# A new order of the first pair's start in a fused attention and feed-forward kernel, with k's first low halves on GpSimd

**Profile.** The page is one execution under the profiler, slowest core; times in us unless marked ns, Lnnn a source line. Parts: engine busy times, 40 slices in busy tenths (PEclk is TensorE's granted clock), DMA queues, the critical chain, the costliest instruction groups (busy, mean ns, idle before and its releaser), DMA issues.

```text
span 863.8 us, 13017 instructions
## 1 busy us (share of the span) xinstructions
PE 835.6 (97%) x3945; PEld 502.8 (58%) x3945; DVE 708.5 (82%) x1637; ACT 386.7 (45%) x568; POOL 501.0 (58%) x474
## 2 busy tenths in 40 slices
PE   4798999999999999999999999999999999999996
PEld 3555555566556565656655665555656655555554
DVE  6877989777887889878887789878787699877987
ACT  3543443445444444444544444344444434444763
POOL 5755557654567456665466555764556654675651
PEclk9999999999999999999999999999999999999995
DMA  3213361233303342152303334043210434102001
GB/s 88 50 26 76 74 158 30 68 86 74 74 14 90 83 114 60 25 131 56 72 23 73 88 75 122 14 109 85 62 37 18 116 73 129 26 16 59 1 13 38
DMA packets 40278, 56.70 MB, mean 66 GB/s; under 512 B 6928, under 2 KB 17168, under 8 KB 39696
## 3 DMA queue, kind: packets, MB, share of 16 engines
q1 hardware_dynamic: 40208, 55.86, 26.6%
HBM read 4.33 MB, written 1.05 MB: 6 GB/s over the span
## 4 chain that ended last, share of the span: by engine, by line
PE 87%; POOL 3%; DVE 1%; issue 1%; ACT 1%; ACTq 0%; POOLq 0%; DVEq 0%
PE o_ps L804 28%; PE max L767 15%; PE st L783 14%; PE st L786 14%; PE misc L729 3%; PE misc L706 3%; POOL acc L1411 2%; PE misc L659 2%; PE misc L660 1%; PE misc L661 1%; PE misc L672 1%; PE misc L674 1%; PE misc L673 1%; PE misc L702 1%; POOL probs L1386 0%
## 5 line engine op out<-in xcount | busy, mean ns | idle before, releaser
L1411 POOL TENSOR_TENSOR acc<-acc,probs 128x512 f32<-128x512 f32 (+5 forms) x256 | 337.5, 1318 | 195.4 <-ACT probs L950 180.8
L950 ACT ACTIVATE probs<-st 128x1024 f32<-128x1024 f32 (+1 forms) x320 | 281.3, 896 | 363.3 <-PE st L786 358.2
L1105 DVE TENSOR_REDUCE part_max<-max 128x1 f32<-128x512 f32 (+1 forms) x384 | 247.3, 664 | 44.4 <-PE max L767 42.2
L804 PE MATMUL o_ps<-probs,v 128*64 128x512 f32 (+3 forms) x1280 | 270.9, 542 | 1.4 <-POOL probs L1386 1.2
L1139 DVE TENSOR_TENSOR acc<-acc,probs 128x512 f32<-128x512 f32 (+1 forms) x192 | 164.3, 856 | 2.3 <-POOL probs L1386 1.3
L804 PEld LDWEIGHTS o_ps<-probs,v 128*64 128x64 f32 x1280 | 76.7, 136 | 126.7 <-issue 84.0
L1407 POOL TENSOR_TENSOR acc<-probs 128x512 f32<-128x512 f32 (+2 forms) x32 | 54.6, 1706 | 89.4 <-ACT probs L950 89.4
L1114 DVE CUSTOM_DVE_ANT_0 junk<-max,mask_qk 128x256 f32<-128x256 f32 (+1 forms) x252 | 84.8, 336 | 9.2 <-PE max L767 6.3
L1386 POOL TENSOR_SCALAR_AFFINE_SELECT probs<-probs 128x256 f32<-128x256 f32 x128 | 65.6, 513 | 42.8 <-ACT probs L950 42.2
L1018 DVE TENSOR_TENSOR stage<-misc,stage 128x512 fp32r<-128x512 f32 x56 | 38.6, 689 | 42.2 <-ACT stage L893 42.2
L1113 DVE TENSOR_REDUCE part_max<-max 128x1 f32<-128x256 f32 x124 | 59.0, 475 | 9.7 <-PE max L767 8.1
(11 more groups left out here) (206 smaller groups left out, 1270.1 us busy)
## 6 DMA issues: line engine op xcount, KB each, us to landing
kx_1a<-stage SPq DMA_DIRECT2D x32, 128.0 KB, 2.3
kx_1b<-stage SPq DMA_DIRECT2D x32, 128.0 KB, 2.3
qx_1a<-stage SPq DMA_DIRECT2D x32, 128.0 KB, 2.3
qx_1b<-stage SPq DMA_DIRECT2D x32, 128.0 KB, 2.3
v<-xn SPq DMA_DIRECT2D x4, 1024.0 KB, 4.7
kx_0a<-stage SPq DMA_DIRECT2D x24, 128.0 KB, 2.3
kx_0b<-stage SPq DMA_DIRECT2D x24, 128.0 KB, 2.3
qx_0a<-stage SPq DMA_DIRECT2D x24, 128.0 KB, 2.3
```

The costliest lines, as they stand in the source:

```text
L804: mm = pe.matmul(o_ps[HEAD * h:HEAD * (h + 1), c0:BLOCK], v_sb[pair.parity][:, j, HEAD * h:HEAD * (h + 1)], probs[u % RING][:, h, c0:BLOCK ...
L950: act.activation(probs[u % RING][:, :, c0:BLOCK], st_ps[u % 2][:, :, c0:BLOCK], ACT.Exp, scale=SCALE).then_inc(probs_done, 1)
L1105: dve.tensor_reduce(part_max[:, b, row, ch:ch + 1], logits[:, 0:w], AX.X, ALU.max).then_inc(max_taken, 1)
L1411: pool.tensor_tensor(to[:, :, c0:BLOCK], to[:, :, c0:BLOCK], probs[u % RING][:, heads, c0:BLOCK], ALU.add).then_inc(acc_pool, 1)
```

**Old kernel.**

| | before |
|---|---|
| median of 3 runs | 865.69 us (865.38 to 867.95) |
| the profiled execution: its time | 865.54 us |
| its span | 863.8 us |
| TensorE (PE) busy | 835.6 us, 97% of the span |
| VectorE (DVE) busy | 708.5 us, 82% |
| ScalarE (ACT) busy | 386.7 us, 45% |
| GpSimd (POOL) busy | 501.0 us, 58% |
| TensorE's share of the chain that ended last | 87% |

**Task.**

```python
# x: (1, 2048, 128); 16 heads of 64; Wq, Wk, Wv: (128, 1024); Wo: (1024, 128); all float32
def attn(x, Wq, Wk, Wv, Wo, bo):
    q, k, v = (split_heads(x @ W) for W in (Wq, Wk, Wv))        # (1, 16, 2048, 64)
    logits = einsum('nhid,nhjd->nhij', q, k) / 8 + causal       # -1e9 above the diagonal
    out = einsum('nhij,nhjd->nhid', softmax(logits), v)
    return merge_heads(out) @ Wo + bo

def ffn(x, ternary_weight, bias, act_scale):
    scale = maximum(act_scale, 1e-5)
    x_dq = clip(round(x / scale), -127, 127) * scale
    return x_dq @ (ternary_weight - 1).T + bias                  # 128 x 128

x = x + attn(layernorm(x), ...)
x = x + ffn(layernorm(x), ...)
```

**Patch.** The list BEFORE has a new order and ends at item 53 instead of 59. From step 8 on, the odd steps 9, 11, 13, 17, 35 and 37 take a third item, issued behind the unit's scores, until the loop is 44 ahead as before. In pair 0, k's low halves of blocks 0 and 1 are made by GpSimd from a spare copy that ScalarE makes of the projection, as those of blocks 2 and 3 were already; VectorE made them before. The high part of the first split of the weights goes from VectorE to ScalarE. GpSimd's constant rows of the second set of buffers are made in two places in the list instead of ahead of it. Items 0 to 2 need only block 0 of x, and items 0 to 3 may start ahead of block 1's k. Block 1's v projections, the turn of block 1 and the roots of blocks 1 to 3 have new places, and in the loop two events of pair 0's first round (the shift of block 3 and k's block 2 of pair 1) change places.

```diff
+START_ITEMS = 54
+THIRD_ITEM = (9, 11, 13, 17, 35, 37)
...
-    16: ("v", 1, 1), 17: ("q", 1, 1), 18: ("out", 0, 1), 19: ("shift", 0, 3), 20: ("v", 1, 2), 21: ("k", 1, 2),
+    16: ("v", 1, 1), 17: ("q", 1, 1), 18: ("out", 0, 1), 19: ("k", 1, 2), 20: ("v", 1, 2), 21: ("shift", 0, 3),
...
 BEFORE = [
-    ("ln", 0), ("split", 0), ("stats", 1), ("turn", 0), ("stats", 2), ("k", 0), ("roots", 1), ("q", 0), ("v", 0),
-    ("end", "k", 0), ("norm", 1), ("end", "q", 0), ("turn", 1), ("v", 1), ("k", 1), ("tw", 0), ("items", 0, 4),
-    ("warm", 0), ("q", 1), ("items", 4, 8), ("end", "k", 1), ("turn", 2), ("shift", 0), ("end", "q", 1),
-    ("turn", 3), ("k", 2), ("items", 8, 10), ("q", 2), ("items", 10, 12), ("end", "k", 2), ("unit", 0),
+    ("ln", 0), ("split", 0), ("stats", 1), ("turn", 0), ("stats", 2), ("roots", 1), ("k", 0), ("q", 0), ("norm", 1),
+    ("end", "q", 0), ("spare", "k", 0), ("end", "k", 0), ("turn", 1), ("v", 0), ("items", 0, 4), ("v", 1), ("tw", 0),
+    ("k", 1), ("q", 1), ("items", 4, 8), ("end", "k", 1), ("qy rows", 1), ("end", "q", 1), ("turn", 2), ("shift", 0),
+    ("turn", 3), ("warm", 0), ("items", 8, 10), ("k", 2), ("items", 10, 12), ("unit", 0), ("end", "k", 2), ("q", 2),
     ("items", 12, 14), ("v", 2), ("end", "q", 2), ("items", 14, 16), ("unit", 1), ("items", 16, 18), ("values", 0),
...
-    ("items", 40, 42), ("values", 4), ("items", 42, 44), ("v", 5), ("items", 44, 46), ("unit", 6),
-    ("items", 46, 48), ("values", 5), ("items", 48, 50), ("v", 6), ("items", 50, 52), ("v", 7), ("items", 52, 54),
-    ("sum", 0), ("items", 54, 56), ("unit", 7), ("end", "sum", 0), ("items", 56, 60),
+    ("items", 40, 42), ("values", 4), ("items", 42, 44), ("v", 5), ("items", 44, 46), ("unit", 6), ("items", 46, 48),
+    ("v", 6), ("items", 48, 50), ("v", 7), ("items", 50, 52), ("ky rows", 1), ("unit", 7), ("sum", 0),
+    ("items", 52, 54), ("values", 5), ("end", "sum", 0),
 ]
...
-POOL_HELPS = [e for e in BEFORE if e in [(kind, c) for kind in "kq" for c in range(2, BLOCKS)]]
+POOL_HELPS = [e for e in BEFORE if e in [("k", 0), ("k", 1)] + [(kind, c) for kind in "kq" for c in range(2, BLOCKS)]]
+SPARE_LATER = [e[1:] for e in BEFORE if e[0] == "spare"]
...
+def items_before(now, u):
+
+    if now.is_first:
+        return START_ITEMS + 2 * (u - FIRST) + sum(t < u for t in THIRD_ITEM)
+    return 2 * u + AHEAD
...
-    for k in (2 * u + AHEAD, 2 * u + AHEAD + 1):
+    for k in range(items_before(now, u), items_before(now, u + 1)):
...
# TensorE
-                        pe.wait_ge(drained["k"], 2)
+                        pe.wait_ge(spare_full, POOL_HELPS.index(("k", 1)) + 1)
...
-                    pe.wait_ge(xlo_done, 2)
-                    pe.wait_ge(drained["k"], 1)
                     for k in range(e[1], e[2]):
+                        if k == 0:
+                            pe.wait_ge(xlo_done, 1)
+                            pe.wait_ge(spare_full, POOL_HELPS.index(("k", 0)) + 1)
+                        elif k == 3:
+                            pe.wait_ge(xlo_done, 2)
                         item(Pair(0), k)
...
                 if u % 2:
-                    for of, k in found:
+                    for of, k in found[:2]:
                         item(of, k)
                 if now.exists:
                     scores(now, u)
-                if not u % 2:
+                if u % 2:
+                    for of, k in found[2:]:
+                        item(of, k)
+                else:
                     for of, k in found:
                         item(of, k)
...
# ScalarE
+                elif e[0] == "split":
+                    act.wait_ge(wraw_in, 48)
+                    act.copy(w_split[:, HI, :, :], w_raw[:, :, :]).then_inc(w_hi, 1)
+                elif e[0] == "spare":
+                    act.copy(spare(e[1:]), bank(e[1], Pair(0), e[2])[:, :]).then_inc(spare_full, 1)
...
# VectorE
-                    split_weights(dve, Pair(0))
+                    dve.wait_ge(w_hi, 1)
+                    dve.tensor_tensor(w_split[:, LO, :, :], w_raw[:, :, :], w_split[:, HI, :, :].bitcast(F32),
+                                      ALU.subtract).then_inc(w_done, 1)
...
# GpSimd
-            constant_rows(1)
-            pool.wait_ge(consts, 4)
...
+                elif e[0] == "qy rows":
+                    constant_qy_rows(e[1]).then_inc(consts, 1)
+                    pool.wait_ge(consts, 4)
+                elif e[0] == "ky rows":
+                    wait(pool, acc_pool, sum(UNIT[f[1]][1] > 0 for f in BEFORE[:n] if f[0] == "unit"))
+                    constant_ky_rows(e[1])
+                    pool.wait_ge(consts, 6)
```

More of the change, by code:

```diff
@@ L488, in spare @@
         def spare(e):
-            n = POOL_HELPS.index(e)
+            n = POOL_HELPS.index(e) % BLOCKS
             return yT[:, BLOCK * n:BLOCK * (n + 1)]
@@ L859, in _ @@
                     pe.transpose(st_ps[1][:, 0, 0:P], tw_f[:, :], ident[:, :]).then_inc(twt_turned, 1)
-            pe.wait_ge(consts, 4)
             def step(pair, s):
                 now, u = at_step(pair, s)
+                if pair.is_first and s == UNITS:
+                    pe.wait_ge(consts, 6)
                 found = items_at(pair, s)
                 if u % 2:
-                    for of, k in found:
+                    for of, k in found[:2]:
                         item(of, k)
@@ L983, in _ @@
                     event(e[0], Pair(0), e[1])
-                    if e in POOL_HELPS:
+                    if e in POOL_HELPS and e not in SPARE_LATER:
+                        if POOL_HELPS.index(e) >= BLOCKS:
+                            act.wait_ge(drained["k"], POOL_HELPS.index(e) - BLOCKS + 1)
                         act.copy(spare(e), bank(e[0], Pair(0), e[1])[:, :]).then_inc(spare_full, 1)
@@ L1352, in _, with constant_qy_rows, constant_ky_rows @@
             pool.wait_ge(consts, 2)
-            def constant_rows(i):
+            def constant_qy_rows(i):
                 link(pool.memset(qy[i][A][HEAD:P, :].bitcast(F32), 0.0))
-                link(pool.memset(qy[i][B][0:HEAD, :].bitcast(F32), 0.0))
+                return pool.memset(qy[i][B][0:HEAD, :].bitcast(F32), 0.0)
+            def constant_ky_rows(i):
                 link(pool.memset(ky[i][A][HEAD:P, :].bitcast(F32), 1.0))
@@ L1361, in _ @@
             pool.wait_ge(w_done, 1)
-            constant_rows(0)
+            link(constant_qy_rows(0))
+            constant_ky_rows(0)
             pool.wait_ge(consts, 3)
```

**Effect.** Change in run time: -0.59%.

The changed kernel took 862.98 us, the median of 7 runs (861.61 to 863.28); the kernel before took 867.95 us in 7 runs on the same chips (865.38 to 869.84). The ratio is 0.9941, with a 95% interval of 0.9926 to 0.9956: 5.0 us or 0.59% faster. The profiled execution took 862.19 us, its span is 860.5 us.

The account below looks back on a forecast made before the run. TensorE bounds the kernel, without a gap from 70 us on, so only earlier idle time and slow stretches can be saved: 5.2 us of waits, plus 0.5 for the clock, less 0.5 for third items, giving 860.5 us (857.0 to 864.8).

Parts of the forecast that it names:

- 3.4 us: Start of the kernel: 0.9 us from block 1's earlier normalisation and 2.5 us from waits on VectorE's queue, saved.
- 0.5 us for the clock: Stretches with gaps before about 70 us: a faster granted clock saves 0.5 us, of about 1.6 us if one stays fast.
- the term for the waits behind block 0: TensorE's waits for block 0's row maxima (2.0 us) and ky_0b (1.0 us): 2.5 of 3.0 us saved.
- The term for block 1's earlier normalisation: Block 1's wait for normalised x (2.2 us): normalising ahead of k's low halves and the casts gives back about 0.9 us.
- 1.8 us less 0.5 us: First softmax sum: 1.8 of 2.5 us wait saved; third items of steps 9 to 17 cost 0.5 us on VectorE.
- The rival that was named: First units and third items: TensorE waits for GpSimd's low halves and VectorE; 3 us lost at either, 866.5 us; no separate chance.

**Why the prediction was right.**

The prediction said: TensorE bounds the kernel, only its idle time and slow stretches before 70 us can be saved, and the change saves 5.2 us of them, for 860.5 us (857.0 to 864.8). The kernel took 862.98 us, 5.0 us below before (867.95 us when timed again beside it). The direction and the place are right. That the size is right is in part luck: the terms promised 5.2 us against a profile of before, and between the two profiles only 3.35 us came; the rest came because most executions of before are longer than the one that was profiled. The predicted time itself lies 2.5 us below the measured one, as it started from three runs of before with a median of 865.69 us.

**The main cause.** Two gains of about equal size that add up. The new order up to item 48 (the front) alone made the kernel 0.25% faster (ratio 0.9963 to 0.9987), the new end of the list with 54 items and the third items alone 0.35% (0.9952 to 0.9978), and the whole 0.59%. The first gain needs GpSimd's work: with k's low halves of blocks 0 and 1 put back on VectorE and everything else of the change left in, the kernel took 865.61 us, 0.28% below before (0.9959 to 0.9984), no more than with the new end alone (865.54 us). Four subtractions of 0.67 us leave VectorE's queue there, TensorE gets block 0's row maxima at 23.8 instead of 25.8 us, block 3 of x is turned at 23.91 instead of 27.08 us, and the scores of units 1 to 6 start 2.4 us earlier. From the timelines of before and after:

```profile
25.78 0.27 PE L702 MATMUL misc<-ident,row_max 128*8 128x128 f32 x1 [2.01 <-DVE row_max L1121]
27.08 1.09 PE L832 MATMUL st<-ident,xn 128*128 128x128 f32 x4 [1.03 <-DVE ky_0b L1023]
...
23.79 0.27 PE L712 MATMUL misc<-ident,row_max 128*8 128x128 f32 x1 [1.99 <-DVE row_max L1145]
23.91 0.63 PE L842 MATMUL st<-ident,xn 128*128 128x128 f32 x4
```

The new place of the first items has a share in it as well. Before, VectorE stood idle for 2.25 us ahead of its first reduction, waiting for items that TensorE issued behind block 1's k; now the items stand ahead of it, and VectorE waits 0.73 us:

```profile
20.31 0.29 DVE L1114 CUSTOM_DVE_ANT_0 junk<-max,mask_qk 128x128 f32<-128x128 f32 x1 [2.25 <-PE max L767]
...
18.05 0.29 DVE L1138 CUSTOM_DVE_ANT_0 junk<-max,mask_qk 128x128 f32<-128x128 f32 x1 [0.73 <-PE st L777]
```

The new places without GpSimd's help brought nothing in the times; GpSimd's help with the old places was not timed. The second gain is the wait of 2.5 us at the first softmax sum, which is gone, together with the risk that TensorE's clock falls behind it.

**The front: 3.4 us and 0.5 us for the clock were predicted, 2.45 us came in the trace.** The step that failed is the term for the waits behind block 0: 2.5 of 3.0 us were counted as saved. The wait for the row maxima stayed at 2.0 us, because both TensorE's items and VectorE's reductions moved earlier together; it begins 2.0 us earlier instead of being shorter. Only the 1.0 us for k's low half (ky_0b) went, and 0.6 us came back as a wait for q's low half. What did go as well was not in the sum: 0.9 us in three waits of items for VectorE's reductions (0.35 and 0.42 us among items 4 to 7, 0.16 us at 35.6 us). Counting a wait as saved because its releaser got earlier is right only if the engine that waits doesn't get earlier as well. The term for block 1's earlier normalisation (0.9 us) failed in the same way: its turn starts 1.1 us earlier (14.85 instead of 15.98 us), but the wait ahead of it is 2.12 us against 2.22, since v's first projection, which stood ahead of that turn, now stands behind it. The earlier turn was no gain of its own either: with the low halves on VectorE it was worth 0.2 us in the times, inside the noise. The 0.5 us for the clock did not show in the pace: v's matmuls over 256 columns took 0.41 us at 16 us in both kernels, and from 25 to 30 us the granted clock was 0.66 against 0.68.

**The end: 1.8 us less 0.5 us were predicted, the traces show 0.65 us.** The wait of 2.5 us went completely. Against it, TensorE had gaps of 0.9 us from 80 to 150 us, where it had none, 0.44 us of them at the third item of step 17, a step that stood where VectorE had been seen 98% busy before:

```profile
90.37 0.50 PE L777 MATMUL max<-kx_0b,qx_0b 128*128 128x512 f32 x1 [0.44 <-DVE part_max L1138]
```

That is the changed kernel's timeline; the bracket holds the wait and who ended it. And between unit 6 and the second pair the same matmuls kept TensorE busy for 90.56 us instead of 89.53, 1.0 us more. The kernel with the new end alone has it too (90.63 us), so it comes with the new end; the trace names no wait for it, and its cause stays open. With these the price was 1.9 us instead of 0.5.

**What the sum did not have: the trace of before was of a short execution.** It took 865.54 us, while the median of the kernel before was 868.1 us in 18 runs on another chip. A second profile of the unchanged kernel, at 868.08 us, had the same gaps, but the granted clock was at 0.50 from 70.0 to 73.4 us, where it had been at 1.00, and for about 3 us longer around 30 us; it ran 2.26 us behind the first trace when the second pair began, its span was 1.9 us longer in the end, and its time 2.5 us. The changed kernel has no gap over 2 us from 26 us until the last 20 us, and its seven runs lie within 1.7 us, those of before within 4.5. So of the 5.0 us, 3.35 us are the difference of the two profiles, and the other 1.6 us come from executions of before that are longer than the profiled one. The clock's falls are the likely cause of most of it, which is argued from three profiles and the spreads, not shown by a profile of every run. Two things on record speak against them as the whole cause. Five of the 18 executions of before took 2.4 to 3.0 us more than their span, where the changed kernel's took 1.7 to 2.2 us more, and that part lies outside all of TensorE's work. And the kernel with the new order up to item 48 alone kept the wait of 2.5 us, its profile had the fall, and its six times still lay within 1.2 us: the wait by itself does not make the spread. On a third chip the kernel before had a median of 866.12 us; there the change would probably bring less, which was not timed.

The Trainium skill, "TensorE: Matmul & The Clock Gate", in "Why this matters for your kernels", advises to have no idle gaps of more than about 3 us between bursts of matmuls. By that rule the gap of 2.5 us is safe, and the first trace of before agrees with it; the two profiles in which the clock fell with a gap of 2.51 us do not, and they decide.

**The rival that was named** (the first units wait for k's low halves on GpSimd, and VectorE makes TensorE wait at each third item, 866.5 us) is half true and small: no unit waited for k's low halves, and the gaps behind step 8 came to 0.9 us.

**What to carry to other kernels.**

Where an engine bounds a kernel from some point on, compare the start of the same piece of work in two traces, early, at the seam and late: the differences split the gain without any model. A wait shrinks only if its releaser moves more than the engine that waits; moving work to an idle engine shifts both, and the gain is then how much earlier the chain ends, not the length of the wait. And if timed runs spread much more than usual, look at which of them the profile is: a gap of TensorE that costs 2.5 us in one execution cost 3.7 and 5.2 us in others, so taking it away can be worth more than one trace says.

**What the runs showed of the hardware.**

The granted clock fell with a gap of 2.5 us in two profiles (the kernel with the new order up to item 48 and the old end of the list, and the second profile of before) and did not in the first profile of before, with the same gap and nearly the same work around it; for how long it stayed low differed too, 6.8 us and 3.4 us, at a cost of 2.66 and 1.2 us. Shorter gaps were no protection at the start: in the changed kernel the clock was at 0.50 from 25.3 to 28.7 us, behind gaps of 1.99 and 0.58 us with 0.75 us of work between them.

The column of the granted clock in these profiles does not tell the pace at the start. In the changed kernel it reads 1.00 from 10 to 12 us, and the matmuls over 512 columns take as long there as behind 26 us, where it reads 0.50. Timeline of the changed kernel:

```profile
10.40 0.63 PE L670 MATMUL max<-xT_lo,w_split 128*128 128x512 f32 x1
...
26.43 0.63 PE L670 MATMUL misc<-xT_lo,w_split 128*128 128x512 f32 x1
```

and the stretches:

```profile
10.00:12.00 2.00, 2.00 (x5) 1.61 (x6) 1.93 (x15) 0.00 (x0) 1.94 (x2) 1.00 0.00 0
26.00:28.00 2.00, 2.00 (x6) 1.57 (x7) 1.19 (x4) 1.14 (x3) 1.78 (x3) 0.50 0.00 1
```

The durations of one kind of matmul are the better measure: 0.63 us at the slow pace and 0.40 us at the full one. So the 1.00 of the changed kernel in 15 to 20 us, where before had 0.66, is no gain in itself: its matmuls ran at the slow pace until 18.4 us.
